# Causal attention: value products distributed over four column groups in nine steps, with a new order of work in each head

### Which function is being tuned?

```python
kv_c = x @ W_kv                      # then an RMS norm, times g_kv
q_c = x @ W_q
k_content, v = heads(kv_c @ W_kdec, 16), heads(kv_c @ W_vdec, 16)
q_content = heads(q_c @ W_qdec, 16)
k_rope, q_rope = heads(x @ W_krope, 32), heads(q_c @ W_qrope, 32)   # both rotated
q, k = concatenate([q_content, q_rope]), concatenate([k_content, k_rope])
scores = einsum('bhqd,bhkd->bhqk', q, k) / sqrt(48)
scores = where(tril, scores, -inf)
attn = softmax(scores)
out = einsum('bhqk,bhkd->bhqd', attn, v)
return out.transpose(0, 2, 1, 3).reshape(B, T, 256) @ W_o
```

### What does the change do?

The 36 products of a tile of probabilities with a tile of values, per head, are dealt out so that each of the four column groups gets nine: group w takes query tile w of the first half and then query tile 3 - w of the second half. A round (r) takes the next product of each group, and waits for the latest score step that any of the four needs (`NEEDS`) and for all causal masks up to it. The result of the second half then lies in reverse order of tiles, and the division writes it back in two multiplications, the second one reversed. The order of events is changed in all four slots: the first two value blocks V0 and V1 stand next to each other after the ninth score step, and no value block stands after the sixth score step any more; transposes of the next pair and projections move, with B1 at the start of the second and fourth slot, A1 at the end of the first and third, and the eight projections four to a slot instead of two and six.

```diff
@@ -377,9 +377,13 @@
 NC, NS = len(CH), len(ST)
 DIAGONAL = [u for u in range(NS) if ST[u][1] >= 4 * ST[u][0]]
 ND = len(DIAGONAL)
-VALUES = ((0, 4), (4, 6), (6, 9), (9, NS))
+
+TURNS = [[(0, i, kt) for kt in range(i + 1)] + [(1, 3 - i, kt) for kt in range(8 - i)] for i in range(4)]
+ROUNDS = len(TURNS[0])
+NEEDS = [max(ST.index((c, kt, max(0, kt - 4 * c) * P)) for c, i, kt in (TURNS[w][r] for w in range(4))) for r in range(ROUNDS)]
+VALUES = ((0, 3), (3, 5), (5, 8), (8, ROUNDS))
 NV = len(VALUES)
-GROUP_OF = [v for v, (lo, hi) in enumerate(VALUES) for u in range(lo, hi)]
+GROUP_OF = [next(v for v, (lo, hi) in enumerate(VALUES) if lo <= min(u, ROUNDS - 1) < hi) for u in range(NS)]
 NH = B * HEADS
 NP = NH // 2
 
@@ -390,10 +394,10 @@
 
 
 ORDERS = (
-    "Y2 M1 O0 A0 a0 Y3 Y4 Y5 B0 V0 b0 Y6 Y7 Y8 M0 P0 V1 A1 a1 Y9 Y10 Y11 B1 V2 b1 P1 V3 N0 N1",
-    "Y2 M1 P2 O0 Y3 Y4 Y5 P3 V0 Y6 Y7 Y8 M0 P4 V1 P5 Y9 Y10 Y11 P6 V2 P7 V3 N0 N1",
-    "Y2 M1 O0 A0 a0 Y3 Y4 Y5 B0 V0 b0 Y6 Y7 Y8 M0 V1 A1 a1 Y9 Y10 Y11 B1 V2 b1 V3 N0 N1",
-    "Y2 M1 O0 Y3 Y4 Y5 V0 Y6 Y7 Y8 M0 V1 Y9 Y10 Y11 V2 V3 N0 N1",
+    "Y2 M1 O0 P0 Y3 Y4 Y5 P1 A0 a0 Y6 Y7 Y8 M0 P2 V0 V1 B0 b0 Y9 Y10 Y11 P3 V2 A1 V3 a1 N0 N1",
+    "Y2 M1 B1 O0 b1 Y3 Y4 Y5 P4 Y6 Y7 Y8 M0 P5 V0 V1 P6 Y9 Y10 Y11 P7 V2 V3 N0 N1",
+    "Y2 M1 O0 Y3 Y4 Y5 A0 a0 Y6 Y7 Y8 M0 V0 V1 B0 b0 Y9 Y10 Y11 V2 A1 V3 a1 N0 N1",
+    "Y2 M1 B1 O0 b1 Y3 Y4 Y5 Y6 Y7 Y8 M0 V0 V1 Y9 Y10 Y11 V2 V3 N0 N1",
 )
 
 
@@ -623,14 +627,13 @@
                     n, j = h // J, h % J
                     if v == 0 and h > 0:
                         pe.wait_ge(att_ready, h)
-                    for u in range(*VALUES[v]):
-                        c, kt, lo = ST[u]
-                        pe.wait_ge(exp_done, h * NS + u + 1)
-                        if u in DIAGONAL:
-                            pe.wait_ge(causal, h * ND + DIAGONAL.index(u) + 1)
-                        for i in range(lo // P, 4):
-                            last = pe.matmul(acc[32 * i:32 * i + 32, c * P:(c + 1) * P], vst[:, n % 2, kt, j, :],
-                                             prob[:, u, i * P:(i + 1) * P], start=(kt == 0), stop=(kt == 4 * c + i))
+                    for r in range(*VALUES[v]):
+                        pe.wait_ge(exp_done, h * NS + NEEDS[r] + 1)
+                        pe.wait_ge(causal, h * ND + sum(u <= NEEDS[r] for u in DIAGONAL))
+                        for w in range(4):
+                            c, i, kt = TURNS[w][r]
+                            last = pe.matmul(acc[32 * w:32 * w + 32, c * P:(c + 1) * P], vst[:, n % 2, kt, j, :],
+                                             prob[:, c * 4 + kt, i * P:(i + 1) * P], start=(kt == 0), stop=(kt == 4 * c + i))
                     last.then_inc(av_done, 1)
 
                 def turn_output(h):
@@ -850,9 +853,11 @@
                         dve.wait_ge(att_ready, h)
                     dve.reciprocal(rcp[:], o[:, :, CON]).then_inc(rcp_ready, 1)
                     dve.wait_ge(rcp_ready, h + 1)
-                    dst = att[:, b * BT:(b + 1) * BT, (g * J + j) * CON:(g * J + j + 1) * CON]
-                    dve.tensor_tensor(dst, o[:, :, 0:CON], rcp[:].rearrange("p (t a) -> p t a", a=1).to_broadcast([P, BT, CON]),
-                                      ALU.mult).then_inc(att_ready, 1)
+                    cols = slice((g * J + j) * CON, (g * J + j + 1) * CON)
+                    over = rcp[:].rearrange("p (t a) -> p t a", a=1)
+                    dve.tensor_tensor(att[:, b * BT:b * BT + 4, cols], o[:, 0:4, 0:CON], over[:, 0:4].to_broadcast([P, 4, CON]), ALU.mult)
+                    dve.tensor_tensor(att[:, b * BT + 4:(b + 1) * BT, cols][:, ::-1], o[:, 4:8, 0:CON],
+                                      over[:, 4:8].to_broadcast([P, 4, CON]), ALU.mult).then_inc(att_ready, 1)
 
                 for t in range(BT):
                     arrange(dve, arr_step, t, 0, t, first_arr)
```

### What did one profiled run look like?

The page is one execution under the profiler, slowest core; times in us unless marked ns, Lnnn a source line. Parts: engine busy times, 40 slices in busy tenths (PEclk is TensorE's granted clock), DMA queues, the critical chain, the costliest instruction groups (busy, mean ns, idle before and its releaser), DMA issues. The chain is left out here.

```text
span 923.1 us, 20571 instructions
## 1 busy us (share of the span) xinstructions
PE 849.0 (92%) x7558; PEld 693.8 (75%) x7558; DVE 551.8 (60%) x1507; ACT 397.4 (43%) x886; POOL 254.0 (28%) x581
## 2 busy tenths in 40 slices
PE   5477899999999999999999999986979999999998
PEld 3356678777787777787777877774868888888887
DVE  0836556657657657566576577557674455545554
ACT  2132355545555555555455555444413233323332
POOL 1200055263281461552632811124101011011000
PEclk9587599999999999999999999997989999999999
DMA  8000000000000000000000000020020020020002
GB/s 254 8 0 1 1 2 1 2 1 2 2 2 2 1 2 2 2 1 2 2 2 2 1 2 2 2 83 1 1 69 1 1 69 1 0 68 0 0 0 91
DMA packets 16326, 15.87 MB, mean 17 GB/s; under 512 B 5488, under 2 KB 12912, under 8 KB 16240
## 3 DMA queue, kind: packets, MB, share of 16 engines
q1 hardware_dynamic: 16240, 14.69, 5.1%
HBM read 12.59 MB, written 2.10 MB: 16 GB/s over the span
## 5 line engine op out<-in xcount | busy, mean ns | idle before, releaser
L726 ACT ACTIVATE prob<-sc 128x512 f32<-128x512 f32 (+3 forms) x384 | 175.9, 490 | 138.8 <-PE sc L594 126.4
L803 DVE CUSTOM_DVE_ANT_0 mxp<-mxp,mask_qk 128x512 f32<-128x512 f32 (+3 forms) x256 | 121.3, 514 | 54.7 <-PE mxp L573 54.4
L569 PE MATMUL mxp<-khi,qhi 48*128 48x512 f32 (+3 forms) x384 | 146.8, 382 | 3.1 <-DVE qlo L791 1.5
L590 PE MATMUL sc<-qhi,khi 50*128 50x512 f32 (+3 forms) x384 | 145.2, 378 | 1.9 <-DVE qhi L834 1.7
L759 POOL TENSOR_SCALAR_AFFINE_SELECT prob<-prob 128x128 f32<-128x128 f32 x256 | 70.3, 292 | 267.8 <-ACT prob L726 265.7
L573 PE MATMUL mxp<-khi,qlo 48*128 48x512 f32 (+3 forms) x384 | 134.2, 350 | 0.0
L571 PE MATMUL mxp<-klo,qhi 48*128 48x512 f32 (+3 forms) x384 | 134.2, 349 | 0.0
L592 PE MATMUL sc<-qlo,khi 48*128 48x512 f32 (+3 forms) x384 | 132.8, 346 | 0.0
L594 PE MATMUL sc<-qhi,klo 48*128 48x512 f32 (+3 forms) x384 | 132.4, 345 | 0.0
L1219 DVE TENSOR_TENSOR hm<-sg,pc 128x512 f32<-128x512 f32 x64 | 43.8, 688 | 117.4 <-ACT sg L1141 117.4
L1141 ACT ACTIVATE sg<-pc 128x512 f32<-128x512 f32 x64 | 38.1, 598 | 167.1 <-PE pc L70 167.1
(11 more groups left out here) (194 smaller groups left out, 1843.1 us busy)
## 6 DMA issues: line engine op xcount, KB each, us to landing
gu<-in_guT SPq DMA_DIRECT2D x8, 512.0 KB, 5.0
xT<-in_xT SPq DMA_DIRECT2D x4, 512.0 KB, 7.2
xin<-in_x SPq DMA_DIRECT2D x4, 512.0 KB, 10.0
dn<-in_dnT SPq DMA_DIRECT2D x8, 256.0 KB, 5.1
out_h<-h SPq DMA_DIRECT2D x4, 512.0 KB, 2.9
wkr<-in_W_krope SPq DMA_DIRECT2D x1, 512.0 KB, 5.2
wqx<-in_W_qrope SPq DMA_DIRECT2D x1, 256.0 KB, 5.5
wo<-in_W_o SPq DMA_DIRECT2D x1, 256.0 KB, 3.7
```

Of the source, the lines that this page charges most:

```text
L569: pe.matmul(out, qhi[own, r, q], khi[own, r, keys], start=True, stop=False)
L590: pe.matmul(out, khi[more, r, key], qhi[more, r, q], start=True, stop=False)
L726: act.activation(prob[:, u, lo:W], sc[u % BANKS][:, lo:W], ACT.Exp, scale=SCALE).then_inc(exp_done, 1)
L803: dve.tensor_tensor_reduce(out=chunk, in0=chunk, in1=mask_qk[:, W - w:W], scale=1.0, scalar=LOWEST, op0=ALU.add, op1=ALU.max, accum_out=ro ...
```

### What were the times without the change?

| quantity | value |
|---|---|
| median of 3 runs | 923.62 us (920.15 to 923.8) |
| the profiled execution's own time | 924.84 us |
| its span | 923.1 us |
| TensorE matmuls busy | 849.0 us, 92% of the span |
| VectorE busy | 551.8 us, 60% |
| ScalarE busy | 397.4 us, 43% |
| GpSimd busy | 254.0 us, 28% |
| granted TensorE clock, mean | 0.956 |
| value product: 2304 matmuls | 106.6 us busy, mean 277 ns of one |

### Faster or slower?

Run time went up by 1.1%.

The changed kernel took 932.66 us (930.07 to 936.89) against 923.71 us before, a ratio of 1.011 with a 95% interval of 1.0058 to 1.0163: slower by 1.1%. The profiled execution shown here took 930.11 us, with a span of 928.4 us and a mean granted clock of 0.947 (before: 923.1 us and 0.956).

What follows compares the result with a forecast made beforehand. The prediction took TensorE to bound the attention stage and summed -26 - 7 + 4 + 20 + 7 = -2 us, hence 921 us, range 908 to 934; faster 0.41, same 0.36, slower 0.23.

Steps and rivals of the forecast that it cites:

- value product: Attention on TensorE: nine steps for twelve and one block joint fewer save 0.8 us per head, 26 us over 32 heads.
- query turn: Second and fourth block: turn too near the step reading its second half; 1.3 us of TensorE idleness, 15 times, 20 us.
- The projection that waited for the low queries: Projection for the low query half: its seven waits, 7.0 us, go because three score steps now stand between.
- The key turn right behind a projection: First block of four: key turn after the second projection waits until ScalarE empties the bank; about 4 us more.
- The masks: Second block: two GpSimd rearrangements in a row delay masks of the last values, an estimated 1 us, 7 times.
- The granted clock: TensorE's clock in the attention: the prediction's sum has no term for it.
- The way that was named for a slower result: Second and fourth block: if the query turn costs 2 us rather than 1.3, kernel takes 932 us; slower overall given 0.23.

### Why the kernel became slower, and where the prediction failed

The changed kernel took 932.7 us where 923.7 us stood before, for two reasons. The new order of events costs a little more than the better value product gives; and TensorE's clock, which the forecast left out, fell to half within the attention and added about 6 us in the profiled execution. Most of the order's cost is the query turn (the transposes of the second half of the next pair's queries), which was moved too close to the step that reads their low half: TensorE, which bounds the attention, waited there 15 times 1.2 us, 18.0 us in all.

The length of a group of four heads at full clock separates the two. The attention has eight groups; "over 8 groups" is an estimate from one group. The clock is the mean granted clock of a run, in the median over the runs. The third row leaves out the run of 947.7 us.

| kernel | a group at full clock | over 8 groups, against before | measured, against before | clock |
|---|---|---|---|---|
| before | 63.4 us | | | 0.956 |
| changed | 63.7 us | +2 us | +9.0 us | 0.946 |
| new order, old product | 64.9 us | +12 us | +9.8 us | 0.956 |
| before, query turn late | 64.3 us | +7 us | +7.3 us | 0.956 |
| new product, old order | 63.1 us | -3 us | -3.6 us | 0.955 |
| changed, half of the late turns put back | 62.1 us | -11 us | -6.6 us | 0.952 |
| changed, all turns and projections put back | 60.9 us | -20 us | -20.3 us | 0.955 |

At full clock the new product in joined blocks gives 2.5 us a group and the new order takes 2.8 us of it back. Only in the two kernels with a lower clock is the measured time well above what the groups give, by 7 and 4 us.

Point by point:

- **The value product** was foreseen to give 26 us, from 0.22 us per round (one product in each column group), three rounds and one block joint fewer in each of 32 heads. The mechanism was right and the size a little high: with all turns and projections back in their old places the product was busy 83.9 us for 106.6 us before, 22.7 us less, and that kernel took 903.6 us, 20.3 us less than before. The five joined rounds took 1.30 us. The join belongs to it: with the new product in the old blocks the kernel took 920.8 us, because the first block then sat just behind score steps whose exponentials it needs.
- **The projection that waited for the low queries**, 7.0 us, was foreseen to go, and it went.
- **The key turn right behind a projection**, transposes into the bank that ScalarE must empty first, was foreseen to wait 4 us more; it waited 6.3 us for 2.3 us.
- **The query turn** was foreseen at 15 times 1.3 us, 20 us; it was 15 times 1.2 us, 18.0 us. The chain is the one that was named: turn, high half on ScalarE, division and then low half on VectorE, 2.25 us from first to last. With half of these waits removed the changed kernel took 917.8 us; with the query turn moved late, and two projections behind it, an otherwise unchanged kernel took 931.7 us.
- **The masks** behind two rearrangements on GpSimd were foreseen at 7 us; they were 5.8 us, 7 times 0.8 us.
- **The granted clock** is the step that failed. The forecast added the waits and the product to -2 us, hence 921 us and the greater chance for faster or no change, and took the attention to stay at full clock; a fall was put at nothing, with no reason given. With the measured sizes the same terms still give about -2 us (-22.7 - 7.0 + 4.0 + 18.0 + 5.8); the groups give +2 us, and the 4 us between are assigned to no row. The attention of the profiled execution ended 5.8 us later instead. Its clock was at half, one of the two levels (1.2 and 2.4 GHz), for two stretches of 3.4 us and for the last 7 to 8 us of the attention's matmuls, where the kernel before ran at full clock. The first two lengthened their group by 3.1 us, the last one the last head by 2.7 us: 5.8 us together. The runs without a trace agree: the changed kernel's mean clock was 0.950, 0.947, 0.945 and 0.940, and it took 930.1, 930.1, 935.2 and 936.9 us. That is about 0.8 us for 0.001 of mean clock, as in the kernel before (928.4 us at 0.950, 919.7 us at 0.961); by this estimate the changed kernel at the usual 0.956 would take about 925 us.

So without the falls the kernel would have come out about as fast as before, not faster, and with them it was slower. The way that was named for a slower result, a query turn of 2 us for 1.3 us, gave 932 us: the right time by a wrong cause, which is luck. The turn cost no more than forecast, and the clock did.

What lets the clock fall is only half settled. Each kernel has one trace. All five falls that these show within the attention, ahead of its last head, in three kernels with the late turn, came 0.9 to 1.6 us after TensorE had been idle for 1.2 to 1.3 us in the wait for the query turn; the traces of the kernels without the late turn show none, with the nine-step product or without. But most such waits passed without a fall (13 of 15 in the changed kernel), mask waits of up to 1.2 us brought none, and with the new order under the old product all 15 passed and the clock of the attention stayed at 1.00. The late turn or the new product alone did not lower the usual clock; both together did, more with 15 waits (0.940 to 0.950) than with 8 (0.948 to 0.957). Single runs without a trace stand against a simple rule: 0.942 with the new order and the old product, and 0.944 with the new product and no late turn. That the waits cause the falls is therefore likely, and not shown. Why the clock of the changed kernel fell in its last head, where no wait stands just before, stays open.

The Trainium skill, "TensorE: Matmul & The Clock Gate", in its section "A second HAM failure mode: psum-queue depth-cycling", describes a bf16 kernel in which "the PE micro-idles between MM groups frequently enough that HAM oscillates", and says that time is lost by falling and rising between bursts. The trace agrees in kind, with stretches of 3.4 us at half clock behind idle times of 1.2 us, though only behind 2 of 15. The section "Part 1: The HAM clock gate" of the same page of the Trainium skill says that the ratio is only ever half or full; every record of these traces is 0.5 or 1.0.

### What carries over to other kernels?

When an order of events is changed, price each moved event by its chain to the first reader on the engine that sets the end: here the reader started 2.50 us after the chain began, and TensorE had 1.3 us of work for that time: a loss of 1.2 us every time. A gain and a loss in one change should be taken apart before either is judged; here the same product was worth 2% (1.2 to 2.7%) with the turns where they had been. And where a change adds repeated idle times to a TensorE that has been running at full clock, leave room on the slow side for the clock, since the sum of the waits does not hold it.

### What did the runs show of the hardware that was not expected?

Idle times of 1.2 us were followed by 3.4 us at half clock, in a stage where TensorE was busy 93% of the time, and not reliably: after 2 of 15 in the changed kernel. Each such stretch made the attention about 1.6 us longer.
